# A new order of the recurrence's stages on every engine

**Trace summary.** One profiled execution on the slowest core, in us unless ns is written; L12 is line 12 of the kernel. 1 busy time (PEld: TensorE's weight loads), 2 busy tenths in 40 slices (PEclk: granted clock), 3 DMA queues, 4 the chain that ended last, 5 costly groups with the idle time before them and its releaser, 6 DMA issues. The chain is left out here.

```text
span 598.4 us, 15964 instructions; the slowest of 8 cores (589.5 to 598.4 us)
## 1 busy us (share of the span) xinstructions
PE 459.3 (77%) x6394; PEld 332.6 (56%) x6394; DVE 404.1 (68%) x1047; ACT 298.6 (50%) x909; POOL 289.5 (48%) x385
## 2 busy tenths in 40 slices
PE   2843579999978998989942888788445789867986
PEld 1543145777746677856622766666322466644875
DVE  3445489886799877677457778652645875579754
ACT  0420147887849888323452545543001586345971
POOL 1803467774476695323338846100424583247731
PEclk9967588999999999999985699978557898998999
DMA  8920001101001101000000000000000011000100
GB/s 227 270 77 1 0 19 37 36 21 27 1 19 37 36 20 28 2 1 0 2 1 2 4 5 4 5 3 4 0 2 0 19 36 27 2 1 19 43 21 24
DMA packets 11114, 16.22 MB, mean 27 GB/s; under 512 B 2336, under 2 KB 6304, under 8 KB 10912
## 3 DMA queue, kind: packets, MB, share of 16 engines
q1 hardware_dynamic: 11040, 15.20, 9.8%
HBM read 8.57 MB, written 0.33 MB: 15 GB/s over the span
## 5 line engine op out<-in xcount | busy, mean ns | idle before, releaser
L985 PE MATMUL bank<-wqkv,hT 128*128 128x512 f32 x104 | 65.6, 764 | 26.9 <-DVE rot_s L482 22.4
L757 ACT ACTIVATE probs<-logits,neg_max 128x128 f32<-128x128 f32 x208 | 81.0, 395 | 2.7 <-DVE neg_max L437 2.6
L288 POOL TENSOR_TENSOR probs<-probs,sums 128x512 f32<-128x512 f32 x52 | 54.1, 1041 | 30.1 <-DVE sums L449 30.1
L717 ACT ACTIVATE sq<-bank 128x1024 f32<-128x1024 f32 x26 | 26.6, 1023 | 80.8 <-PE bank L985 80.6
L305 POOL TENSOR_TENSOR rot_c<-rot_c,rot_s 128x1024 f32<-128x1024 f32 x26 | 61.4, 2362 | 0.0
L311 POOL TENSOR_TENSOR rot_c<-rot_c,rnorm 128x1024 f32<-128x1024 f32 x26 | 49.5, 1902 | 6.3 <-ACT rnorm L741 4.0
L985 PEld LDWEIGHTS bank<-wqkv,hT 128*128 128x128 f32 x104 | 21.7, 231 | 51.4 <-issue 47.3
L1092 PE MATMUL bank<-hnT,w 128*128 128x256 f32 (+1 forms) x168 | 40.4, 380 | 5.2 <-DVE rot_s L482 3.8
L432 DVE TENSOR_TENSOR logits<-bank,mask 128x512 f32<-128x512 f32 x52 | 35.3, 678 | 9.8 <-PE bank L1076 9.7
L757 ACT ACTIVATION_READ_ACCUMULATOR probs<-logits,neg_max 128x1 f32 x208 | 40.0, 192 | 0.0
L437 DVE TENSOR_REDUCE neg_max<-logits 128x4 f32<-128x512 f32 x52 | 35.7, 686 | 1.8
(11 more groups left out here) (293 smaller groups left out, 1175.9 us busy)
## 6 DMA issues: line engine op xcount, KB each, us to landing
v<-v SPq DMA_DIRECT2D x48, 128.0 KB, 2.3
wqkv<-in_wqkv_dram SPq DMA_DIRECT2D x1, 1536.0 KB, 13.5
rope_raw<-in_rope_dram SPq DMA_DIRECT2D x1, 1024.0 KB, 8.6
w<-in_w_dram SPq DMA_DIRECT2D x1, 682.0 KB, 12.5
a_x<-in_x_own_dram SPq DMA_DIRECT2D x2, 256.0 KB, 4.4
x_res<-in_x_ring_dram SPq DMA_DIRECT2D x1, 512.0 KB, 10.7
wo<-in_wo_dram SPq DMA_DIRECT2D x1, 512.0 KB, 13.1
a_weights<-in_a_w_dram SPq DMA_DIRECT2D x1, 448.0 KB, 4.4
```

Of the source, the lines that this page charges most:

```text
L288: nc.gpsimd.tensor_tensor(f.probs[:, g % 4, heads], f.probs[:, g % 4, heads], f.sums[:, g % 4, 1, heads].unsqueeze(2).to_broadcast([P, H / ...
L757: last = nc.scalar.activation(f.probs[:, g % 4, h, :], f.logits[:, g % 2, h, :], ACT.Exp, bias=f.neg_max[:, g % 4, h:h + 1], accum_out=f.s ...
L985: last = nc.tensor.matmul(mem.bank12[:, a * 512:(a + 1) * 512], f.hT[:, c0:c0 + P], mem.wqkv[:, s.layer(g), a * 512:(a + 1) * 512], start= ...
```

**Timings so far.**

- time, median of 3 runs: 605.29 us (605.28 to 607.6)
- span of the profiled execution, slowest core: 598.4 us
- spans of the 8 cores: 589.5 to 598.4 us
- TensorE, VectorE busy, share of the span: 77%, 68%
- ScalarE, GpSimd busy, share of the span: 50%, 48%
- first and last start of a matmul of the level products: 324.4 and 401.3 us
- last start of a state addition on VectorE: 422.4 us

**Reference program.**

```python
def wkv7(r, w, k, v, a, b):              # per batch: T=1024 tokens, 2 heads of 64 channels
    decay = jnp.exp(w_)
    def step(S, inp):
        rt, dt, kt, vt, at, bt = inp
        sa = jnp.einsum('bhij,bhj->bhi', S, at)
        S = S * dt[:, :, None, :] + sa[..., None] * bt[:, :, None, :] + vt[..., None] * kt[:, :, None, :]
        y = jnp.einsum('bhij,bhj->bhi', S, rt)
        return (S, y)
    _, ys = jax.lax.scan(step, S0, (r_, decay, k_, v_, a_, b_))
...
x = x + _L0_attn_a_ref(_layernorm(x, axis=-1), ...)    # linear attention
x = x + _L0_ffn_ref(_layernorm(x, axis=-1), ...)       # two layers of local attention and MLP
x = x + _L0_attn_b_ref(_layernorm(x, axis=-1), ...)    # time mixing, around wkv7
x = x + _L0_ffn_ref(_layernorm(x, axis=-1), ...)       # the same two layers again
return x
```

**Modification.**

```diff
--- before.py
+++ after.py
@@ -150,12 +150,16 @@
 }
 
 
-def by_step(n, stages):
-
-    for k in range(n + max(age for age, _ in stages)):
+R_BEGIN = [0, 3507, 7042, 10910, 14530, 18555, 22170, 26033]
+
+
+def by_step(begin, stages):
+
+    of = {k: i for i, k in enumerate(begin)}
+    for k in range(begin[0] + min(age for age, _ in stages), begin[-1] + max(age for age, _ in stages) + 1):
         for age, stage in stages:
-            if 0 <= k - age < n:
-                stage(k - age)
+            if k - age in of:
+                stage(of[k - age])
 
 
 class Stream:
@@ -1780,9 +1784,9 @@
                                         a.decay[:, i % 4, :].unsqueeze(2).to_broadcast([P, NC, D]),
                                         ALU.mult).then_inc(sem["c_diag"], 1)
 
-            by_step(T, [
-                (0, exponents(0)), (0, exponents(1)), (0, exponents(2)), (1, to_end), (2, diagonal),
-                (0, exponents(3)), (0, exponents(4)), (0, last_exponents)])
+            by_step(R_BEGIN, [
+                (1664, exponents(0)), (1363, exponents(1)), (11, exponents(2)), (3593, to_end),
+                (8589, diagonal), (1427, exponents(3)), (-3, exponents(4)), (2215, last_exponents)])
 
         @block.scalar
         def _(act):
@@ -1873,10 +1877,10 @@
                     wait("c_y_done", out_at(i))
                     nc.scalar.copy(a.y_tok[:, i, :], mem.bank3[:, 0:P]).then_inc(sem["c_y_ready"], 1)
 
-            by_step(T, [
-                (3, partial(hats, 1)), (3, block_diagonal), (3, solved), (2, power(0)), (1, r_by_head), (2, turned),
-                (2, power(1)), (0, exps), (3, own), (2, power(2)), (4, outputs), (2, partial(hats, 0)),
-                (2, power(3))])
+            by_step(R_BEGIN, [
+                (1657, partial(hats, 1)), (-912, block_diagonal), (2880, solved), (-550, power(0)),
+                (-1273, r_by_head), (2341, turned), (360, power(1)), (-5579, exps), (4405, own),
+                (692, power(2)), (8263, outputs), (2137, partial(hats, 0)), (1728, power(3))])
 
         @block.vector
         def _(dve):
@@ -2005,12 +2009,13 @@
                     added.then_inc(sem["c_s_ready"], 1)
                 return add
 
-            by_step(T, [
-                (1, level_inputs(0)), (1, level_inputs(3)), (1, from_start), (2, factor(1)), (3, chunk_parts),
-                (0, level_inputs(4)), (1, accumulate(0)), (2, factor(2)), (1, accumulate(1)), (3, state(0)),
-                (1, accumulate(2)), (2, factor(3)), (1, accumulate(3)), (3, state(1)), (1, accumulate(4)),
-                (2, factor(4)), (1, accumulated), (3, state(2)), (0, level_inputs(1)), (0, level_inputs(2)),
-                (1, first_factor), (3, state(3))])
+            by_step(R_BEGIN, [
+                (-1992, level_inputs(0)), (-1599, level_inputs(3)), (-1163, from_start), (1204, factor(1)),
+                (5631, chunk_parts), (-1539, level_inputs(4)), (-1058, accumulate(0)), (2474, factor(2)),
+                (-859, accumulate(1)), (6529, state(0)), (-692, accumulate(2)), (2677, factor(3)),
+                (-442, accumulate(3)), (7005, state(1)), (-311, accumulate(4)), (3032, factor(4)),
+                (569, accumulated), (7264, state(2)), (-2861, level_inputs(1)), (-1268, level_inputs(2)),
+                (685, first_factor), (8910, state(3))])
 
         @block.tensor
         def _(pe):
@@ -2190,11 +2195,12 @@
                     last.then_inc(sem["c_s_done"], 1)
                 return products
 
-            by_step(T, [
-                (0, low_levels), (3, state_outputs(1)), (1, factor(2)), (2, state(0)), (1, square(3)),
-                (0, high_level), (1, factor(3)), (2, state(1)), (2, own_outputs), (1, factor(4)), (0, turn),
-                (2, state(2)), (1, solve), (0, square(0)), (2, state_outputs(0)), (2, state(3)), (0, values),
-                (0, square(1)), (1, chunk_parts), (0, factor(1)), (1, own), (0, square(2))])
+            by_step(R_BEGIN, [
+                (-3059, low_levels), (6245, state_outputs(1)), (-743, factor(2)), (4234, state(0)),
+                (544, square(3)), (-2884, high_level), (617, factor(3)), (4742, state(1)), (4910, own_outputs),
+                (754, factor(4)), (-1775, turn), (4758, state(2)), (1369, solve), (-1568, square(0)),
+                (5374, state_outputs(0)), (5481, state(3)), (-660, values), (-1479, square(1)),
+                (2599, chunk_parts), (-1045, factor(1)), (3642, own), (-102, square(2))])
 
 
 def time_mixing_outputs(nc, mem, a, sem):
```

**Estimate beforehand.** TensorE was taken to set the pace of the recurrence. New waits of 10 us over seven tiles, less perhaps 6 us for instruction fetching, made about 4 us more: 609 us expected, between 598 and 618.

**Outcome.** Slower: a run takes 2.9% more time than it did.

| | before | with the change |
|---|---|---|
| time, median | 606.18 us (605.28 to 607.6, 4 runs) | 624.5 us (623.1 to 626.15, 4 runs) |
| ratio, 95% interval | | 1.029 (1.0255 to 1.0326) |
| the change again, on another chip, beside before | 594.83 us (7 runs) | 613.5 us (4 runs), ratio 1.0316 (1.0274 to 1.0358) |

The change makes the kernel 18 to 19 us slower.

The account below looks back on a forecast made before the run.

Parts of the forecast that it names:

- The new waits add up to 10 us: Recurrence, over seven tiles: round trips of about 1 us a tile plus another half microsecond for level inputs, 10 us.
- TensorE bounds the recurrence: Recurrence, steady stretch: TensorE busy 8.15 of 10 us; an order wins back only some tenths of a microsecond per tile.
- Neighbouring stages cost a round trip of 0.4 us: TensorE's square(0)/square(1), state(1)/state(2), factor(1) close to factor(2): 0.4 us a pair, about 1 us a tile.
- VectorE's level inputs: Four of the next tile's five come after factor(1): 3.3 us against some 3 us of TensorE work; perhaps half a microsecond shows.
- While TensorE waits its instructions can be fetched: TensorE in the recurrence: fetching during the new waits takes perhaps 6 us of the 10 us away.
- Sum of the waits, 4 us: Whole forecast: 10 us of new waits, less perhaps 6 us for fetching, makes about 4 us more; first tile's wait stays.
- a stretch at 0.66 that might go away: Recurrence, faster side: this stretch and sooner draining give 3 us each, round trips hidden, about 599 us; chance of faster 0.29.

**Why the prediction was right in its direction and far too small.**

The forecast was 609 us, 4 us slower, between 598 and 618; measured were 624.5 us beside 606.2, and 613.5 beside 594.8 on another chip, 18 to 19 us slower.

The main cause: in the new order TensorE, which sets the pace of the recurrence, comes to its waits before VectorE and ScalarE have answered. Its waits for them rise from 2.8 to 20.5 us a core. The recurrence becomes 15.2 us longer in two parts: 8.7 us are idle time, and 6.5 us are the same matmuls taking longer, because the many short gaps make the granted clock fall to 1.2 GHz more often (49.4 us a core at half clock, 25.8 before). Of the 18.7 us between the medians on one chip some 3 us are not split: about 2 us of them come from the profiled execution of before, whose cores took 592.6 us on average and 590.6 us in the runs.

Two terms of the forecast's sum failed: the new waits, put at 10 us, were 17.7 us, and the lower clock, which stood in the sum at nothing, cost 6.5 us.

Point by point:

- **TensorE bounds the recurrence, and an order can win little in the steady part.** Right: it was busy for 81 of 95 us, and 9.9 of its 13.4 idle us were issue.
- **Neighbouring stages cost a round trip of 0.4 us, about 1 us a tile.** Right. With the change the waits for the additions behind state and factor and for the copies of powers before `square` were 9.8 us over 8 tiles, and single gaps 0.34 and 0.44 us. With two such pairs a tile alone moved together in the kernel before, they were 6.9 us.
- **VectorE's level inputs, now behind factor(1), make low_levels half a microsecond late a tile.** The place was right, the size too large: without the first tile's, the waits for the level inputs rose by 2.1 us over 8 tiles (0.7 to 2.8), not 3.5.
- **The new waits add up to 10 us.** This term was undersized: the waits rose by 17.7 us. Left out was ScalarE's list, which the prediction didn't look at. It puts `r_by_head` behind other copies, and TensorE waits 3.8 us for it; copies of powers and of the own part that `factor` and `state` need add 1.3 and 1.0 us. With `r_by_head` alone put earlier the ratio to before went from 1.032 to 1.026; with ScalarE's and GpSimd's new lists alone, beside the old ones of VectorE and TensorE, that wait was 14.3 us on the slowest core and the kernel 4.3% slower than before.
- **While TensorE waits its instructions can be fetched, which takes 6 us away.** Right in kind, and larger: issue, idle time for which the profile shows no wait, fell by 8.8 us, from 9.9 to 1.1. With the pairs alone moved in the kernel before, 6.1 us of new waits added no idle time, as issue fell by 5.8; with four ages moved to pull the pairs apart waits fell by 6.9 us and issue rose to 5.0. That issue is the fetching of instructions no run shows; that one kind of gap takes the other's place is measured.
- **Sum of the waits, 4 us.** The idle time rose by 8.7 us (17.7 less 8.8; gaps too short to have a releaser make the rest).
- **The clock.** This step was missing. The prediction had the clock only as a way to be faster, a stretch at 0.66 that might go away, and put no price on the other way. Four things show the price. In one execution of the changed kernel two cores had 31 to 34 us at half clock and took 104 to 105 us, six had 53 to 58 us and took 111 to 113 us, and of these core 5 and core 0 differ by less than 1.3 us in idle time. One more matmul behind three hand-overs of each tile, 24 in all, made the changed kernel faster, ratio 1.019 instead of 1.032, with half-clock time back at 28.4 us. Where TensorE waited longest, with the old lists of VectorE and TensorE beside the new ones of ScalarE and GpSimd, half-clock time was longest, 61 us. And over the kernel before and the five orders tried, all with the same 3,084 records, busy time goes with half-clock time: 81.2, 82.6, 84.0, 85.0, 87.7 and 91.5 us beside 25.8, 30.8, 37.7, 41.0, 49.4 and 61.2 us. The idle time is 13.4 us in the first two and rises with the others to 25.4 us.

The Trainium skill, page "TensorE: Matmul & The Clock Gate", section "A second HAM failure mode: psum-queue depth-cycling", tells that short idle moments between groups of matmuls can make the clock go back and forth between its two levels. The traces agree: on core 0 of the changed kernel the clock was 0.84 from 350 to 360 us, 0.52 in the next 10 us and back at 1.00 from 390 us on, with no gap of TensorE over 1.8 us after 330 us. The same page of the Trainium skill, section "Terms", prices time at half clock at one half; by that, as an estimate, 23.6 us more of it would cost 11.8 us. The traces show 6.5 us more of busy time, which is the price to use here.

What stays open: with four ages moved to pull the pairs apart the kernel was still 1.7% slower than before, with 13.6 us of waits and 37.7 us at half clock; the rest was not taken apart further. The new lists of VectorE and of GpSimd were never put back alone, so what each engine's list costs by itself is not known. Which gaps bring the clock down is not known either: on core 0 it stayed at 1.00 from 390 to 400 us, though TensorE was idle for 2.1 us there.

**What to carry to other kernels.**

In a program that several engines run in order, look at the new order of the pacing engine and ask at each of its waits where the partner's answer stands in the partner's own list; one list read alone, as here TensorE's, misses what another engine hands over late. Price a new gap on TensorE twice, once as idle time, of which gaps of issue can give part back, and once as a lower clock for the work around it. Read the granted clock per stretch and per core before comparing lengths: two cores of one execution with nearly the same idle time differed by 7 us, all of it in the busy time.

**What the runs showed of the hardware that was not expected.**

- The clock fell though no gap of TensorE was over 1.8 us long: on core 0 of the changed kernel it was 0.84 from 350 to 360 us, with 2.5 us idle, and 0.52 from 360 to 370 us.
- 24 matmuls more, into columns that nothing reads, took about 7 us off the changed kernel's time by ratio: the half-clock time fell from 49.4 to 28.4 us a core.
- Gaps of issue, 9.9 us a core in the kernel before, fall to 1.1 us when TensorE waits elsewhere for 17.7 us more. New waits need not add idle time: with 6.1 us of them it stayed at 13.4 us. They were not free, as half-clock time rose by 5.0 us and that kernel was 4.5 us slower.
- One profile of the changed kernel had a clock of 0.81 from 100 to 170 us on all 8 cores, in code that the change doesn't touch; the second profile of the same kernel had 1.00 there, and its recurrence began at 313 to 318 us instead of 323 to 327.
